# Eight-core LoRA chain: piece 4 split in three passes behind the low-rank product, piece 9 exact, rows ahead of t, another order in the down stage

## The chip, the cores and the metric

One Trainium2 chip, all eight NeuronCores, one launch. Each core computes one of the eight batch entries from its own copy of the weights' stream, without talking to the others. The metric is the device time of the slowest core in microseconds, the median of three runs.

## The reference

Four layers are added onto x, one after the other, per batch entry (128 x 512, float32). Layer 0 is a gated feed-forward block in which each of the three projections has a low-rank part chosen by an index; layers 1 to 3 are a low-rank product alone, a dense product with a low-rank part, and one with a bias as well.

```python
def lora_add(base, inp, A, B):                 # A, B picked by the entry's index, rank 16
    t = einsum('bri,bni->bnr', Ab, inp)
    return base + einsum('bor,bnr->bno', Bb, t) * 0.5
gate = lora_add(x @ W_gate.T, x, A_gate, B_gate)    # 512 -> 1376
up   = lora_add(x @ W_up.T,   x, A_up,   B_up)
act  = silu(gate) * up
x = x + lora_add(act @ W_down.T, act, A_down, B_down)
x = x + (x @ B1.T) @ A1.T                            # layer 1
x = x + x @ W2.T + 0.5 * (x @ A2) @ B2.T             # layer 2
x = x + x @ W3.T + bias + (x @ A3.T) @ B3.T          # layer 3
```

## The kernel before, in words

The weights come in 20 pieces of mostly 128 x 1024 floats (512 KB), in the order in which they are used: pieces 0 to 4 hold gate and up for the first 512 of the 1376 columns (chunk 0), 5 to 8 for the next 512 (chunk 1), 9 and 10 for the last 352 (chunk 2, two tiles of the contraction in each, 1408 columns a piece), 11 to 15 the down projection, 16 and 17 layer 2, 18 and 19 layer 3. SyncE issues them all from one queue. Pieces 11 to 19 go into the places of pieces 2 to 10 and wait until those have been used (`piece`, L273).

A product with a weight piece is made in one of two ways. *Exact* (`gu_exact`, L587): a plain float32 matmul from the raw piece `w_raw`, which the profile shows as two weight loads and two records per matmul. *Split* (`gu_split`, L599, `pair`, L648): ScalarE copies the piece to the fp32r type (high half, `unit_hi`, L341), VectorE subtracts to get the rest (low half, `unit_lo`, L458), both into `w_hl`; TensorE then makes three fp32r passes, high and low half of x with the high half of the weight (`w_part` 0), and the high half of x with the low half of the weight (`w_part` 1). The list EXACT (L49) says which pieces are exact: 0 to 5.

The low-rank part of gate and up: GpSimd gathers the rows of A by index (`gu_a`) and of B (`gu_b`). VectorE copies A into three blocks (`a_copies`, L462, `gu_a_cols`), TensorE multiplies them with x (the low-rank product, L688 to L690, 96 x 128), ScalarE scales it to t (L387), VectorE makes the middle block of t the rest (L519). The rows of B are brought into three blocks per chunk: ScalarE the first (`gu_b_hi`, L355), VectorE the second and third (`gu_b_rest`, L472). `gate_up_lora(c)` (L615) adds t times these rows to the banks of chunk c.

Then per chunk: ScalarE silu(gate), VectorE times up (`product`), TensorE transposes to `act` in four tiles of 128 (`act_transpose`, L624), ScalarE and VectorE split it (`act_hi_part`, `act_lo_part`). The down stage multiplies act with pieces 11 to 15 (`down_pair`), makes the down low-rank product in three parts (`down_low`, L634), whose sum ScalarE copies into the last rows of `act_tail` (L413), and an exact tail matmul that adds that and the last 96 rows. What follows (x transposed, layers 1 to 3) is not touched.

The order on each engine is written out by hand; every engine works its list strictly in that order, and a semaphore wait holds up all that stands behind it. On ScalarE (L376 to L413) the copy of the two bias rows of layer 3 (L383) stands ahead of t; on VectorE (L501 to L542) the rest of the bias row (L513) stands ahead of `gu_a_cols`:

```python
            dve.wait_ge(bias_hi, 1)
            lo(l3_b_rows[ROWS:ROWS + 1, :], ...).then_inc(bias_ready, 1)
            a_copies("gu_a", gu_a_cols, gu_a_raw[:, :])
```

`keep_warm(n)` (L580) issues n matmuls on zeros while TensorE has nothing else to do.

## Time and profile before

| | us |
|---|---|
| median of three runs (lowest, highest) | 59.17 (58.68, 59.75) |
| the profiled execution, its own time | 58.81 |
| its span on the slowest core, core 7 | 56.9 |
| spans of the other cores | 55.4 to 56.5 |
| TensorE busy in the span, with matmuls | 49.0 |
| VectorE, ScalarE, GpSimd busy | 32.9, 29.8, 20.2 |

Times in the rows are microseconds from the start of the span of the core named. A busy TensorE is not one at its peak, since matmuls overlap and their ends are modelled; the starts are what to read. The weight loads have a line of their own (PEld). The DMA engines are full from about 3 to 39 us and move 11.9 MB.

### The profile page before, as it was taken

The numbers are of one execution on the slowest core, as the hardware profiler recorded it, in microseconds if no ns is written. First come the engines' busy times: TensorE is split into PE (matmuls) and PEld (weight loads), VectorE is DVE, ScalarE is ACT, GpSimd is POOL, SyncE is SP. The second block draws the span as 40 slices with busy tenths as digits, with TensorE's granted clock in tenths as the row PEclk, the third lists the DMA queues.
The fourth block names the chain that finished last, engine by engine and source line by source line (L and its number), as shares of the span: only waits on it lengthen the run. The fifth ranks groups of instructions, "written<-read, shape, count | busy, mean of one in ns | idle before, by whom it ended". The sixth has DMA issues, their size and how long they took to land.

```text
span 56.9 us, 817 instructions; the slowest of 8 cores (55.4 to 56.9 us)
## 1 busy us (share of the span) xinstructions
PE 49.0 (86%) x299; PEld 38.8 (68%) x299; DVE 32.9 (58%) x55; ACT 29.8 (52%) x56; POOL 20.2 (35%) x22
## 2 busy tenths in 40 slices
PE   1985998792999969999999999988999999899920
PEld 1963854130844637857999999957887999699700
DVE  3002043102069999969989997599626735787310
ACT  1800044000199493599199862939668839941320
POOL 4000860000000078669898820491593570000000
PEclk9999999999999999999999999999999999999999
DMA  0299889999999998999999999994000000000022
GB/s 0 43 332 201 279 317 297 314 303 252 335 403 350 343 344 279 336 341 324 335 314 295 292 303 323 375 340 190 14 0 12 0 0 6 0 0 0 0 86 98
DMA packets 3799, 11.91 MB, mean 209 GB/s; under 512 B 674, under 2 KB 946, under 8 KB 3796
## 3 DMA queue, kind: packets, MB, share of 16 engines
q1 hardware_dynamic: 3332, 11.15, 61.5%
q0 software_dynamic: 320, 0.71, 4.3%
q8 instruction: 2, 0.03, 0.2%
q10 hardware_dynamic: 144, 0.01, 0.2%
q14 instruction: 1, 0.01, 0.1%
HBM read 11.60 MB, written 0.26 MB: 209 GB/s over the span
## 4 chain that ended last, share of the span: by engine, by line
PE 45%; DMA 22%; DVE 14%; ACT 9%; issue 4%; ACTq 0%
PE banks L573 40%; DMA gu_a_raw<-gu_a,index 14%; DMA index_parts_sb<-index_parts 8%; DVE w_hl L456 6%; ACT w_hl L339 4%; DVE gu_b_rows L456 3%; PE banks L672 3%; PE banks L630 2%; DVE gu_b_rows L475 2%; ACT act_hl L339 1%; ACT out_nat L339 1%; DVE gu_a_cols L465 1%; ACT x_nat L339 1%; ACT t_gate L387 1%; DVE t_gate L519 1%
## 5 line engine op out<-in xcount | busy, mean ns | idle before, releaser
L456 DVE TENSOR_TENSOR w_hl<-w_raw,w_hl 128x512 fp32r<-128x512 f32 (+2 forms) x19 | 19.2, 1039 | 2.9 <-ACT w_hl L339 2.8
L573 PE MATMUL banks<-w_hl,x_hl 128*128 128x256 f32 (+2 forms) x90 | 16.9, 325 | 0.7 <-DVE w_hl L456 0.5
L339 ACT ACTIVATE w_hl<-w_raw 128x512 fp32r<-128x512 f32 (+2 forms) x19 | 15.8, 856 | 0.2 <-DMA w_raw<-down_pairs 0.2
L573 PEld LDWEIGHTS banks<-w_hl,x_hl 128*128 128x128 f32 x90 | 13.3, 189 | 2.4 <-DVE w_hl L456 1.3
L573 PE MATMUL banks<-w_raw 128*128 128x512 f32 x20 | 9.8, 613 | 1.3 <-DMA w_raw<-piece 0.8
L573 PE MATMUL banks<-w_hl,act_hl 128*128 128x256 f32 x60 | 7.9, 286 | 0.0
L573 PE MATMUL banks<-warm 128*128 128x256 f32 x32 | 6.8, 357 | 1.2 <-DVE warm L501 1.2
L573 PEld LDWEIGHTS banks<-w_hl,act_hl 128*128 128x128 f32 x60 | 7.5, 190 | 0.1
L573 PEld LDWEIGHTS banks<-w_raw 128*128 128x128 f32 x20 | 3.4, 189 | 5.2 <-issue 2.4
L573 PEld LDWEIGHTS banks<-warm 128*128 128x128 f32 x32 | 5.4, 242 | 1.7 <-DVE warm L501 1.2
L300 POOL DMA_INDIRECT down_a_raw<-down_a,index x1 | 1.7, 1749 | 12.2 <-DMA w_raw<-gu 12.2
L300 POOL DMA_INDIRECT l_a_raw<-l_a,index x3 | 4.7, 1583 | 1.2 <-DMA w_raw<-gu 0.7
L328 POOL CAST l_b_rows<-l_b_rows 32x512 fp32r<-32x512 f32 x4 | 2.5, 631 | 6.6 <-ACT l_b_rows L339 6.6
L329 POOL TENSOR_TENSOR l_b_rows<-l_b_raw,l_b_rows 32x512 fp32r<-32x512 f32 x3 | 4.1, 1381 | 0.2
L387 ACT ACTIVATE t_gate<-banks,index_parts_sb 96x128 fp32r<-96x128 f32 x1 | 0.4, 363 | 6.0 <-PE banks L573 6.0
L339 ACT ACTIVATE act_hl<-banks 128x512 fp32r<-128x512 f32 (+1 forms) x3 | 1.6, 526 | 2.8 <-PE banks L630 2.8
L300 POOL DMA_INDIRECT l_b_raw<-l_b,index x2 | 2.8, 1410 | 0.5 <-issue 0.5
L339 ACT ACTIVATE x_hl<-w_raw 128x512 fp32r<-128x512 f32 x1 | 0.6, 630 | 4.5 <-DMA w_raw<-piece 4.5
L339 ACT ACTIVATE l_b_rows<-l_b_raw 32x512 fp32r<-32x512 f32 (+1 forms) x4 | 2.5, 618 | 1.0 <-DMA l_b_raw<-l_bias 1.0
L300 POOL DMA_INDIRECT gu_a_raw<-gu_a,index x1 | 1.1, 1140 | 4.3 <-DVE index L508 4.3
L465 DVE COPY gu_a_cols<-gu_a_raw 128x384 f32<-128x384 f32 x1 | 0.4, 361 | 3.7 <-DMA gu_a_raw<-gu_a,index 3.7
L505 DVE TENSOR_TENSOR index_scaled<-index_parts_sb 128x9 int32<-128x9 int32 x1 | 0.2, 170 | 3.7 <-DMA index_parts_sb<-index_parts 3.7
(70 smaller groups left out, 56.0 us busy)
## 6 DMA issues: line engine op xcount, KB each, us to landing
w_raw<-gu SPq DMA_DIRECT2D x7, 512.0 KB, 12.2
w_raw<-down_pairs SPq DMA_DIRECT2D x5, 512.0 KB, 13.8
w_raw<-l_w SPq DMA_DIRECT2D x4, 512.0 KB, 13.3
w_raw<-gu SPq DMA_DIRECT2D x2, 704.0 KB, 16.1
w_raw<-piece SPq DMA_DIRECT2D x1, 448.0 KB, 5.9
w_raw<-piece SPq DMA_DIRECT2D x1, 320.0 KB, 4.1
out<-out_nat SPq DMA_DIRECT2D x2, 128.0 KB, 1.7
w_raw<-down_tail SPq DMA_DIRECT2D x1, 192.0 KB, 14.2
```

Source lines behind the costliest of these rows:

```text
L300: nc.gpsimd.indirect_dma_start(out=dst, out_offset=None, in_=tables[name], in_offset=bass.IndirectOffsetOnAxis(ap=index[0:ROWS_OF[name], a ...
L328: nc.gpsimd.tensor_copy(rows[block * BLOCK:(block + 1) * BLOCK, :], high).then_inc(l_rows_ready, 1)
L329: nc.gpsimd.tensor_tensor(rows[(copies + 1) * BLOCK:(copies + 2) * BLOCK, :], raw, high, ALU.subtract).then_inc(l_rows_ready, 1)
L339: return nc.scalar.activation(dst, src, ACT.Copy)
L387: nc.scalar.activation(t_gu[w][:, :], low("gu", slice(0, ROWS)), ACT.Copy, scale=gu_scale[w]).then_inc(t_hi, 1)
L456: return nc.vector.tensor_tensor(dst, src, hi.bitcast(F32), ALU.subtract)
L465: nc.vector.tensor_copy(cols[:, :, :, :], v).then_inc(cols_copied, 1)
L475: nc.vector.tensor_copy(gu_b_chunk(gu_b_rows, slice(BLOCK, 2 * BLOCK), c), raw).then_inc(b_copied, 1)
L519: nc.vector.scalar_tensor_tensor(out=t_gu[w][mid, :], in0=low("gu", mid), in1=t_gu[w][mid, :].bitcast(F32), scalar=gu_scale[w][mid, :], op ...
L573: return nc.tensor.matmul(dst, stationary, moving, start=start, stop=True, skip_group_check=True)
L630: last = nc.tensor.transpose(banks[0:cols, ACT_T, tile(j)], act_nat[:, f * P:f * P + cols], identity[:, :])
L672: last = nc.tensor.matmul(banks[:, bank, tile(i)], x_nat[:, tile(2 * h + i)], identity[:, :], is_transpose=True, start=(i == 0), stop=True ...
```

## The change

Piece 4 goes from the exact to the split pieces; its high half is made on ScalarE ahead of the bias rows, its low half on VectorE behind `gu_a_cols`, and TensorE takes it right behind the low-rank product. The rows of B of chunks 0 and 1 are made ahead of t on both engines, those of chunk 2 later. Piece 9 becomes exact, so its halves go. TensorE takes the first passes of piece 6 ahead of the low-rank part of chunk 1. In the down stage the transposes of chunk 2 and the low-rank parts move up, piece 13 and 14 back, on TensorE, and piece 14's halves move behind the last part of act on ScalarE and VectorE. The warm-up matmuls are 14 and 7 instead of 12 and 10.

```diff
--- before.py
+++ after.py
@@ -46,12 +46,12 @@
 GATE0_AT, UP0_AT = 0, 1024
 
 
-EXACT = C0 + [5]
+EXACT = [0, 1, 2, 3, 5, 9]
 OVER = {11: 2, 12: 3, 13: 4, 14: 5, 15: 6, 16: 7, 17: 8, 18: 9, 19: 10}
 RAW_AT = [RAW_GU[n] if n not in OVER else RAW_GU[OVER[n]] for n in range(PIECES)]
 
 
-SPLIT = [n for n in C1 if n not in EXACT] + C2 + DOWN + W2 + W3
+SPLIT = [4] + [n for n in C1 if n not in EXACT] + [n for n in C2 if n not in EXACT] + DOWN + W2 + W3
 SPLIT_AT = {n: sum(PIECE_COLS[m] for m in SPLIT[:i]) for i, n in enumerate(SPLIT) if n not in W2 + W3}
 SPLIT_COLS = SPLIT_AT[15] + 1024
 SPLIT_AT |= {n: 1024 * i for i, n in enumerate(W2 + W3)}
@@ -379,21 +379,22 @@
             act.wait_ge(w_landed[0], 16)
             act.wait_ge(w_landed[1], 16)
             copy(x_hl[:, 0, :], x_raw(0, KT)).then_inc(x_hi, 1)
+            unit_hi(4, None)
             act.wait_ge(bias_landed, 16)
             copy(l3_b_rows[ROWS:L3_ROWS, :], l3_b_raw[ROWS:L3_ROWS, :]).then_inc(bias_hi, 1)
+            for c in range(2):
+                gu_b_hi(c)
             act.wait_ge(low_done, LOW_N["gu"])
             act.wait_ge(index_landed, 16)
             for w in range(2):
                 nc.scalar.activation(t_gu[w][:, :], low("gu", slice(0, ROWS)), ACT.Copy,
                                      scale=gu_scale[w]).then_inc(t_hi, 1)
-            for c in range(CHUNKS):
-                gu_b_hi(c)
             unit_hi(6, None)
             silu(0)
             unit_hi(7, None)
             unit_hi(8, None)
+            gu_b_hi(2)
             act_hi_part(0, CHUNK_TILES[0])
-            unit_hi(9, None)
             silu(1)
             unit_hi(10, None)
             act_hi_part(1, CHUNK_TILES[1])
@@ -402,10 +403,10 @@
             silu(2)
             a_hi("down_a", down_a_cols, down_a_raw[:, 0:(FT - 1) * RANK], RANK)
             unit_hi(13, None)
-            unit_hi(14, None)
             act.wait_ge(act_transposed, CHUNKS)
             copy(act_tail[0:TAIL, :], banks[0:TAIL, ACT_T, tile(2)]).then_inc(act_tail_ready, 1)
             act_hi_part(2, CHUNK_TILES[2][:2])
+            unit_hi(14, None)
             b_hi_rows(gathered["l1_b"], l1_b_rows[0:BLOCK, :], l1_b_raw[:, :])
             unit_hi(15, 0)
             unit_hi(15, 1)
@@ -513,20 +514,21 @@
             lo(l3_b_rows[ROWS:ROWS + 1, :], l3_b_raw[ROWS:ROWS + 1, :],
                l3_b_rows[ROWS:ROWS + 1, :]).then_inc(bias_ready, 1)
             a_copies("gu_a", gu_a_cols, gu_a_raw[:, :])
+            unit_lo(4, None)
             mid = slice(BLOCK, 2 * BLOCK)
+            for c in range(2):
+                gu_b_rest(c)
             dve.wait_ge(t_hi, T_HI_N["up"])
             for w in range(2):
                 nc.vector.scalar_tensor_tensor(
                     out=t_gu[w][mid, :], in0=low("gu", mid), in1=t_gu[w][mid, :].bitcast(F32),
                     scalar=gu_scale[w][mid, :], op0=ALU.mult, op1=ALU.subtract).then_inc(t_ready, 1)
-            for c in range(CHUNKS):
-                gu_b_rest(c)
             unit_lo(6, None)
             product(0)
             unit_lo(7, None)
             unit_lo(8, None)
             act_lo_part(0, CHUNK_TILES[0])
-            unit_lo(9, None)
+            gu_b_rest(2)
             product(1)
             unit_lo(10, None)
             act_lo_part(1, CHUNK_TILES[1])
@@ -535,8 +537,8 @@
             product(2)
             a_lo("down", down_a_cols, down_a_raw[:, 0:(FT - 1) * RANK], RANK)
             unit_lo(13, None)
+            act_lo_part(2, CHUNK_TILES[2][:2])
             unit_lo(14, None)
-            act_lo_part(2, CHUNK_TILES[2][:2])
             a_copies("l1_a", l1_a_cols, l1_a_raw[:, :])
             unit_lo(15, 0)
             unit_lo(15, 1)
@@ -590,6 +592,12 @@
                     last = mm(gate_bank(0), x_raw(0), w_raw[:, GATE0_AT:GATE0_AT + HID], start=True)
                 elif n == 1:
                     last = mm(up_bank(0), x_raw(0), w_raw[:, UP0_AT:UP0_AT + HID], start=True)
+                elif n in C2:
+                    w = raw_piece(n)
+                    for i in range(2):
+                        k, at = 2 * C2.index(n) + i, 2 * i * CHUNK_W[2]
+                        for dst, col in ((gate_bank(2), at), (up_bank(2), at + CHUNK_W[2])):
+                            last = mm(dst, x_raw(k), w[:, col:col + CHUNK_W[2]], start=(k == 0))
                 else:
                     c, k, w = (0, n - 1, raw_piece(n)) if n in C0 else (1, n - C1[0], raw_piece(n))
                     mm(gate_bank(c), x_raw(k), w[:, 0:HID], start=(k == 0))
@@ -597,9 +605,9 @@
                 last.then_inc(exact_used, 1)
 
             def gu_split(n, w_part):
-                c = 1 if n in C1 else 2
+                c = 0 if n in C0 else 1 if n in C1 else 2
                 width = CHUNK_W[c]
-                tiles = [C1.index(n)] if c == 1 else [2 * C2.index(n), 2 * C2.index(n) + 1]
+                tiles = {0: [n - 1], 1: [n - C1[0]], 2: [2 * (n - C2[0]), 2 * (n - C2[0]) + 1]}[c]
                 if w_part:
                     pe.wait_ge(w_lo, UNIT_N[(n, None)])
                 else:
@@ -674,9 +682,9 @@
                 last.then_inc(signal, 1)
 
             pe.wait_ge(warm_zeroed, 1)
-            keep_warm(12)
+            keep_warm(14)
             gu_exact(0)
-            keep_warm(10)
+            keep_warm(7)
             gu_exact(1)
             pe.wait_ge(identity_ready, 1)
             for k in range(KT):
@@ -688,32 +696,32 @@
             for k in range(KT):
                 last = mm(low("gu", slice(0, ROWS)), three_blocks(gu_a_cols, k), x_raw(k), start=(k == 0))
             last.then_inc(low_done, 1)
-            gu_exact(4)
+            pe.wait_ge(x_lo, X_N["x"])
+            gu_split(4, 0)
+            gu_split(4, 1)
             gu_exact(5)
             gate_up_lora(0)
+            gu_split(6, 0)
             gate_up_lora(1, last=False)
-            pe.wait_ge(x_lo, X_N["x"])
-            gu_split(6, 0)
             gu_split(6, 1)
             gu_split(7, 0)
             act_transpose(0)
             gu_split(7, 1)
             gu_split(8, 0)
             gu_split(8, 1).then_inc(gate_up_done, 1)
-            gu_split(9, 0)
-            gu_split(9, 1)
+            gu_exact(9)
             act_transpose(1)
             gu_split(10, 0)
             gu_split(10, 1)
             gate_up_lora(2)
             down_pair(11)
             down_pair(12)
-            down_pair(13)
             act_transpose(2)
             down_low(0)
             down_low(1)
+            down_pair(13)
+            down_low(2)
             down_pair(14)
-            down_low(2)
             pe.wait_ge(tail_landed, 16)
             pe.wait_ge(gathered["down_b"], 16)
             pe.wait_ge(down_t_ready, 1)
```

The start of ScalarE's list, as a difference: `w_hl<-w_raw 128x1024` is a high half (piece 4 the first, piece 6 the last of these rows), `l_b_rows<-l_b_raw 2x512` the bias rows.

```order
 L378 ACTIVATE scratch<-scratch 128x1
 L339 ACTIVATE x_hl<-w_raw 128x512
+L339 ACTIVATE w_hl<-w_raw 128x1024
 L339 ACTIVATE l_b_rows<-l_b_raw 2x512
-L387 ACTIVATE t_gate<-banks,index_parts_sb 96x128
-L387 ACTIVATE t_up<-banks,index_parts_sb 96x128
 L339 ACTIVATE gu_b_rows<-gu_b_raw 32x512 x2
-L339 ACTIVATE gu_b_rows<-gu_b_raw 32x352
+L390 ACTIVATE t_gate<-banks,index_parts_sb 96x128
+L390 ACTIVATE t_up<-banks,index_parts_sb 96x128
 L339 ACTIVATE w_hl<-w_raw 128x1024
```

The high half of piece 4 now stands ahead of the bias rows, and two copies of B's rows ahead of t.

VectorE over the same stretch, before: `l_b_rows 1x512` is the rest of the bias row.

```order
L456 TENSOR_TENSOR x_hl<-w_raw,x_hl 128x512
L456 TENSOR_TENSOR l_b_rows<-l_b_raw,l_b_rows 1x512
L465 COPY gu_a_cols<-gu_a_raw 128x384
L519 SCALAR_TENSOR_TENSOR t_gate<-banks,index_parts_sb,t_gate 32x128
L519 SCALAR_TENSOR_TENSOR t_up<-banks,index_parts_sb,t_up 32x128
L475 CAST gu_b_rows<-gu_b_raw 32x512
L456 TENSOR_TENSOR gu_b_rows<-gu_b_raw,gu_b_rows 32x512
```

and now:

```order
L457 TENSOR_TENSOR x_hl<-w_raw,x_hl 128x512
L457 TENSOR_TENSOR l_b_rows<-l_b_raw,l_b_rows 1x512
L466 COPY gu_a_cols<-gu_a_raw 128x384
L457 TENSOR_TENSOR w_hl<-w_raw,w_hl 128x1024
L476 CAST gu_b_rows<-gu_b_raw 32x512
L457 TENSOR_TENSOR gu_b_rows<-gu_b_raw,gu_b_rows 32x512
```

The bias row and the column copy keep their places; the low half of piece 4 and four instructions on B's rows moved in ahead of t.

TensorE from the low-rank product on, before (`w_raw` exact, `w_hl,x_hl` split):

```order
L573 MATMUL banks<-w_raw,gu_a_cols 96x128 x4
L573 MATMUL banks<-w_raw 128x512 x4
L573 MATMUL banks<-gu_b_rows,t_gate 128x512
L573 MATMUL banks<-gu_b_rows,t_up 128x512
L573 MATMUL banks<-gu_b_rows,t_gate 128x512
L573 MATMUL banks<-gu_b_rows,t_up 128x512
L573 MATMUL banks<-w_hl,x_hl 128x512 x10
```

and now:

```order
L575 MATMUL banks<-w_raw,gu_a_cols 96x128 x4
L575 MATMUL banks<-w_hl,x_hl 128x512 x6
L575 MATMUL banks<-w_raw 128x512 x2
L575 MATMUL banks<-gu_b_rows,t_gate 128x512
L575 MATMUL banks<-gu_b_rows,t_up 128x512
L575 MATMUL banks<-w_hl,x_hl 128x512 x4
L575 MATMUL banks<-gu_b_rows,t_gate 128x512
```

Six split matmuls of piece 4 stand where two exact ones stood, and four of piece 6 between the two low-rank parts.

## Rows read from the trace of the kernel before

**Rows 1.** The view of the cores, slowest core: span and mean granted clock.

```profile
core 7: 56.9 us, clock 1.000
```

**Rows 2.** Chain of waits of core 7, in order of time: start, duration, what.

```profile
5.75 8.05 DMA gu_a_raw<-gu_a,index
...
14.24 1.13 PE banks L573 x8
...
28.27 6.58 PE banks L573 x50
...
41.14 0.44 PE banks L672 x2
```

**Rows 3.** Timeline of TensorE, core 7: start, duration, operation, count, idle before.

```profile
11.23 1.98 PE L573 MATMUL banks<-w_raw 128*128 128x512 f32 x4 [0.40 <-DMA w_raw<-gu]
...
15.20 3.60 PE L573 MATMUL banks<-w_raw 128*128 128x512 f32 x8
...
19.66 1.08 PE L573 MATMUL banks<-w_hl,x_hl 128*128 128x512 f32 x4
21.20 1.66 PE L573 MATMUL banks<-w_hl,x_hl 128*128 128x512 f32 x6 [0.46 <-DVE w_hl L456]
...
23.06 4.78 PE L573 MATMUL banks<-w_hl,x_hl 128*128 128x512 f32 x20
...
28.03 2.18 PE L573 MATMUL banks<-w_hl,x_hl 128*128 128x352 f32 x12
...
38.62 1.10 PE L573 MATMUL banks<-w_raw,act_tail 128*128 128x256 f32 x4 [0.45 <-ACT act_tail L413]
```

**Rows 4.** Timeline of ScalarE and VectorE, core 7, in order of time.

```profile
8.78 0.62 ACT L339 ACTIVATE l_b_rows<-l_b_raw 2x512 fp32r<-2x512 f32 x1 [0.98 <-DMA l_b_raw<-l_bias]
...
9.44 0.69 DVE L456 TENSOR_TENSOR l_b_rows<-l_b_raw,l_b_rows 1x512 fp32r<-1x512 f32 x1 [0.91 <-ACT l_b_rows L339]
...
13.83 0.36 DVE L465 COPY gu_a_cols<-gu_a_raw 128x384 f32<-128x384 f32 x1 [3.70 <-DMA gu_a_raw<-gu_a,index]
...
16.68 0.42 DVE L475 CAST gu_b_rows<-gu_b_raw 32x512 fp32r<-32x512 f32 x1
...
17.13 0.68 DVE L456 TENSOR_TENSOR gu_b_rows<-gu_b_raw,gu_b_rows 32x512 fp32r<-32x512 f32 x1
17.34 1.04 ACT L339 ACTIVATE w_hl<-w_raw 128x1024 fp32r<-128x1024 f32 x1
...
25.24 1.63 DVE L456 TENSOR_TENSOR w_hl<-w_raw,w_hl 128x1408 fp32r<-128x1408 f32 x1 [0.50 <-ACT w_hl L339]
```

**Rows 5.** Piece 4's issue and landing: cores 7, 3, 0; then TensorE of core 3.

```profile
2.95 0.44 SPq L279 DMA_DIRECT2D w_raw<-gu  x1
w_raw<-gu SPq DMA_DIRECT2D x1, 512.0 KB, 9.8
...
w_raw<-gu SPq DMA_DIRECT2D x1, 512.0 KB, 10.6
...
w_raw<-gu SPq DMA_DIRECT2D x1, 512.0 KB, 9.5
...
8.99 3.70 PE L573 MATMUL banks<-w_raw 128*128 128x512 f32 x8
```

**Rows 6.** End of core 5, then core 7: last matmul, then stretch with granted clock.

```profile
52.87 0.28 PE L573 MATMUL banks<-l_b_rows,t_l 98*128 98x256 f32 x1
...
54.50:55.00 0.50, 0.00 (x0) 0.00 (x0) 0.00 (x0) 0.00 (x0) 0.00 (x0) 0.75 0.66 227
...
54.04 0.28 PE L573 MATMUL banks<-l_b_rows,t_l 98*128 98x256 f32 x1
...
56.00:57.00 1.00, 0.00 (x0) 0.00 (x0) 0.00 (x0) 0.00 (x0) 0.00 (x0) 1.00 0.03 8
```

**Rows 7.** Warm-up matmuls between pieces 0 and 1: core 7, then core 5.

```profile
5.46 1.75 PE L573 MATMUL banks<-warm 128*128 128x256 f32 x10
...
5.45 2.46 PE L573 MATMUL banks<-warm 128*128 128x256 f32 x10
```

## The prediction, made before the changed kernel was run

> **What bounds the kernel now.** I read the views from the outside in. The view of the cores comes first: the slowest is core 7 with a span of 56.9 us, and the eight lie within 1.5 us, so whatever makes one core late sets the time [rows 1]. The chain of waits of core 7, in order of time, shows where its span is made. The gather of the gate/up A rows, issued at 5.75, takes 8.05 us, TensorE's low-rank product follows at 14.24, and from 28.27 on nearly every link is TensorE up to the end of the down stage at 41.14, where the first transposes of x stand [rows 2]. Behind 41.14 the change touches nothing. So two numbers decide: when the low-rank product starts (I call it S, 14.24 here), and how long TensorE then needs to 41.14, which is 26.90 us.
>
> The timeline of TensorE on core 7 shows how tight this second stretch is [rows 3]. Pieces 2 and 3 end at 11.23 plus 4 x 0.43 = 12.95, and TensorE then pauses 1.3 us for the gathered columns. From S on the large gaps are few: it could have gone on at about 20.5 (the four split matmuls at 19.66 last 0.86) and waits until 21.20 for VectorE's low half of piece 6, it loses some 0.9 us around piece 9 between 24.9 and 27.7, and it loses 0.45 us at 38.62 for the copy of the down low-rank product.
>
> **The change, part by part.** All on core 7 and against its own execution: 58.81 us, of which 56.9 are the span and 1.9 lie around it. This execution is 0.36 us under the median of the three runs, 59.17.
>
> 1. Piece 4. Exact, a piece of 1024 columns costs eight weight loads and records at steps of 0.43 us, (3.60 - 0.59)/7 in the group of eight of 128x512 at 15.20, but that group is two pieces, so one is 4 x 0.43 = 1.71 us. Split, it is six matmuls at about 0.22 (the four at 19.66 last 1.08 with one tail of some 0.4), 1.3 us. TensorE gains 0.4 [rows 3]. The split adds 1.04 us on ScalarE and some 1.2 on VectorE (1.63 for 1408 columns). Both have nothing else in hand there (VectorE is idle for 3.7 us ahead of the column copy, ScalarE from the bias copy until t), so as work it is hidden [rows 4].
>
> 2. Its place in the queues is not hidden. ScalarE now waits for piece 4 ahead of the copy of the bias rows. VectorE's bias row waits for that copy, and gu_a_cols stands behind the bias row. Before, all of this was over by 10.13 [rows 4]. Piece 4 lands at 2.95 + 9.8 = 12.75 on core 7, at 2.96 + 10.6 = 13.56 on core 3 and at 2.89 + 9.5 = 12.39 on core 0 [rows 5]. Behind the landing stand in a row: piece 4 on ScalarE 1.04, bias 0.62, bias on VectorE 0.69, columns 0.36, together 2.71, and about 0.04 net for the handovers [rows 4]. So S becomes the landing of piece 4 plus 2.75: 15.5 on core 7 (1.26 later), 16.3 on core 3 and 15.15 on core 0. The late gather, which made core 7 the slowest, no longer decides; the late piece 4 does.
>
> 3. Rows ahead of t. On VectorE the low half of piece 4 starts at S and takes 1.2, two pairs of rows take 1.17 each ([rows 4]: cast at 16.68, subtraction to 17.81), and the two t instructions 0.6: t is ready at S + 4.15. TensorE needs 0.96 + 1.3 + 1.71 = S + 4.0 for its part ahead of it, a wait of 0.15. The rows of B have landed by then: before, their cast ran at 16.68 without a wait, and VectorE gets to them at S + 1.2 = 16.7. Then follow 0.43 + 0.86 + 0.43 + 0.43 + 0.86 us of matmuls and the transposes with their 0.6, so the next part starts at S + 7.75. Before it started at 23.06 = S + 8.82 [rows 3]. Gain 1.07.
>
> 4. Piece 9. Split it was 12 matmuls of 352 columns at 0.165, 2.0 us, and TensorE waited about 0.9 us around it. Exact it is eight records of 704 instead of 1024 columns at 0.43 x 352/512 = 0.30, 2.4 us, an estimate from the wider form. From S + 7.75 come 1.72 us of pieces 7 and 8, 2.4 of piece 9 and 0.45 of transposes: piece 10 starts at S + 12.3 against 28.03 = S + 13.79 [rows 3]. The gain so far is 1.5 (nearest rows give 1.2 to 1.7, as the 352 form may carry an overhead of 0.1 per matmul). VectorE loses 1.63 of work there [rows 4] and gets 0.88 of rows back, and its product stands ready some 1 us before TensorE leaves piece 9, so this cover holds.
>
> 5. Down stage. The low-rank product now ends ahead of pair 14, so the 0.45 us at 38.62 goes [rows 3]: ScalarE's copy has 1.5 us of pair 14 as cover, and what stands ahead of it on ScalarE (pieces 14 and 15) ends 0.8 us before TensorE needs it. Gain 0.4.
>
> 6. Warm-ups. Two more in front and three fewer behind lie in waits for pieces 1 and 2: nothing, at worst 0.4, as TensorE waits again at 11.23. SyncE's waits move by under 1 us, and its transfers land some 13 us after issue behind others: nothing.
>
> Sum: TensorE needs 26.90 - 1.5 - 0.4 = 25.0 from S. The down stage ends at 15.5 + 25.0 = 40.5 on core 7, 0.65 earlier, but at 16.3 + 25.0 = 41.3 on core 3, 0.15 later than the slowest before. At an unchanged clock that is 58.81 + 0.15 = 58.96. The gain of 1.9 is eaten by the start.
>
> 7. The pause. TensorE now stands still from the end of piece 3 to S: 12.95 to 15.5 on core 7, 2.55 us, and on core 3 from 8.99 + 8 x 0.43 = 12.43 to 16.3, 3.9 us [rows 5]. Before, it was 1.3 on core 7. The end of the run shows what a still TensorE does: on core 5 the last matmul ends at 53.15 and the granted clock falls to its lower level (2.4 to 1.2 GHz) at 54.75, 1.6 us later (0.75 over the half microsecond from 54.5 is half of it at 0.5); on core 7 it had not fallen at 57, 2.7 us after 54.32 [rows 6]. So pauses of 2.5 to 3.9 us on eight cores will bring it down on several, and the slowest core counts. How long it stays down is read at the start: matmuls of 256 columns go at 0.23 us on core 5 (ten in 2.46 with one tail) where core 7 has 0.15 or less at the same time, although the granted column says 1.00 there, so I trust the pace. Counted from the first warm-up at 1.19, core 7 was at full pace by about 5.4 and core 5 only by about 7: 4.2 to 5.8 us [rows 7]. Half pace over such a stretch of dense work costs half of it, 2.1 to 2.9; the lower bound is 0 (no fall) and, if all but one core escape, it lands on a core with 0.65 in hand. I take 2.1, the nearer to the row of core 7: 58.96 + 2.1 = **61.1 us**.
>
> The Trainium skill, page "TensorE: Matmul & The Clock Gate", section "Why this matters for your kernels", asks for no idle gap of over about 3 us between bursts of matmuls. By that rule core 3 falls and core 7 does not, and the sum stays 61.1. The row of core 5 shows a fall after 1.6 us, so here the trace is stricter than the rule.
>
> **Rivals.** *No fall.* The pause stays harmless, as on core 7's end over 2.7 us. Then late start and saved work cancel: 59.0, between 58.4 and 59.6 by how piece 4 lands. For it: core 7 kept its clock through its end and through its pause of 1.3 us. Against: core 5's end, and pauses twice as long on all eight. *The gain stays.* If S hardly moves, because piece 4 lands early on all cores (12.4 as on core 0) and the gather late, as on core 7, the end comes at 15.15 + 25.0 = 40.15, 1.0 earlier, and with less overhead in piece 9 and an S near the gather 57.6. It decides where the latest piece 4 lands before 12.5; three of the rows read show 12.4, 12.75, 13.6, so the slowest rarely obeys. *Longer at half pace.* The clock falls on the core with the latest start and stays down for the 5.8 us of core 5, which costs 2.9, and the latest piece 4 lands 0.5 us later than here: 58.96 + 2.9 + 0.5 = 62.4. *The split gives nothing because ScalarE lags* would be seen as waits for the high halves of pieces 7 and 8; ScalarE has them 0.1 to 0.4 us before TensorE asks, worth at most 0.3, inside each case.
>
> **How the numbers follow.** 0.54 for the forecast (60.4 to 61.9 by itself), 0.29 for no fall, 0.08 for the gain, 0.09 for the longer one. 2% of 59.17 is 1.18 us, about what a measurement of this kernel can tell from no change: 57.99 and 60.35. Slower holds nearly all of the forecast and the longer case, less a little under 60.35: 0.59. Same holds no fall and that little: 0.33. Faster 0.08. The range leaves out about one in ten on each side: 58.3 to 62.4.
>
> **What would show it.** Step 2: gu_a_cols starts 2.3 us or more after piece 4's landing on every core, behind a bias row at 14 us or later. Steps 3 to 5: from S to the first transposes of x 25.0 us on a core at full clock, no wait ahead of the down tail. Step 7: a granted clock under 1.00 between 14 and 22 us on some cores, and exact matmuls of piece 5 at steps of 0.85 rather than 0.43 there. I am wrong if the granted clock holds on all cores, or if the columns are copied as early as before.

## The result and the profile after

The changed kernel takes 63.17 us (median of 4 runs, 62.66 to 63.75), the kernel before 58.92 on the same chip (58.56 to 59.75). The ratio is 1.075, 95% interval 1.068 to 1.082: slower, and by 4.25 us where the forecast had 1.9. The 61.1 us and even the 62.4 us at the top of the range were too low. (Of five kernels below, the profiled execution had one die in a slower state; of these the cores of the other die are read, and a ratio compares executions without that state alone.)

The profiled execution took 62.66 us. The view of its cores: the slowest is now core 6, and only two cores kept a granted clock of 1.00.

```profile
core 3: 57.3 us, clock 1.000
...
core 5: 58.6 us, clock 0.971
core 6: 60.7 us, clock 0.934
core 7: 58.3 us, clock 1.000
```

The chain of waits of core 6, in order of time (start, duration, what), answers to [rows 2]. The gather of the A rows is gone from it. In its place stands piece 4: its transfer until 13.18, then ScalarE's high half, the bias rows on ScalarE and on VectorE, and only then the columns.

```profile
2.88 10.28 DMA w_raw<-gu
13.18 1.06 ACT w_hl L339
14.26 0.63 ACT l_b_rows L339
14.92 0.69 DVE l_b_rows L457
15.64 0.37 DVE gu_a_cols L466
16.01 0.04 issue
16.05 10.32 PE banks L575 x32
```

From the landing to the low-rank product (S) are 2.87 us, and they are 2.87 us on core 0 too (13.51 to 16.38).

The timeline of TensorE on core 6 (start, duration, operation, count, idle before) answers to [rows 3]. Six split matmuls of piece 4 take 2.91 us where core 3 needs 1.64 for the same six, and the four exact ones of piece 5 take 2.64 where a full pace gives 1.88: this is TensorE at its lower clock.

```profile
16.05 2.02 PE L575 MATMUL banks<-w_raw,gu_a_cols 128*96 128x128 f32 x8 [3.19 <-DVE gu_a_cols L466]
17.73 2.91 PE L575 MATMUL banks<-w_hl,x_hl 128*128 128x512 f32 x6
20.43 2.64 PE L575 MATMUL banks<-w_raw 128*128 128x512 f32 x4
```

Stretches of core 6 say the same in the column before the last two (granted clock 0.50 means 1.2 GHz). It is at 0.85 in the mean while TensorE stands still, at 0.50 in the two stretches behind, and back at 1.00 from 22.5 on. The means put the fall at about 15.1 us and the rise at about 22.

```profile
12.87:16.05 3.18, 0.00 (x0) 0.00 (x0) 1.10 (x3) 2.82 (x4) 0.00 (x0) 0.85 1.01 321
16.05:19.00 2.95, 2.94 (x11) 2.75 (x12) 2.83 (x5) 0.90 (x4) 0.00 (x0) 0.50 1.01 328
19.00:21.00 2.00, 2.00 (x5) 1.38 (x5) 1.94 (x4) 0.67 (x1) 0.42 (x1) 0.50 0.98 333
21.00:22.50 1.50, 1.50 (x4) 0.55 (x3) 0.35 (x1) 0.00 (x0) 1.20 (x2) 0.68 0.96 323
22.50:43.84 21.34, 21.34 (x143) 18.44 (x142) 17.43 (x22) 14.91 (x25) 9.77 (x10) 1.00 0.78 255
```

Behind the down stage there is something that the prediction did not have. TensorE's timeline on core 7, a core at full clock:

```profile
41.58 0.44 PE L680 MATMUL banks<-identity,x_nat 128*128 128x128 f32 x2
...
43.06 0.44 PE L680 MATMUL banks<-identity,x_nat 128*128 128x128 f32 x2 [0.92 <-DVE x_nat L500]
```

The second transposes of x wait 0.91 to 0.93 us for VectorE's copy, on every core; before, only core 1 waited (0.50).

The execution is best read by three numbers of each core, all from TensorE's timeline: S; from S to the first transposes of x; from there to the end of the last product. For the kernel before on its slowest core, 7, they are 14.24, 26.90 and 13.18; for the changed one on core 6, 16.05, 27.79 and 14.15. The differences are +1.81, +0.89 and +0.97, together 3.67 of the 3.8 us between the spans. The middle one is two things: on cores 3 and 7, at full clock, it is 25.13 and 25.11, so the work became 1.8 us shorter and the clock took 2.7 back on core 6. The spans and clocks of the other three executions say the same: in all four the slowest core is one with a mean granted clock of 0.934 to 0.936, while most others that fell have 0.963 to 0.972.

### The profile page after: what moved, and what is told of

Its sections match the earlier page's. It is cut to its first block, busy times and chain, and to the rows that moved or that the text cites. A ratio compares the mean times of both kernels' runs of the same rounds, so it can differ in the third digit from the quotient of the medians.

```text
span 60.7 us, 811 instructions; the slowest of 8 cores (57.3 to 60.7 us)
## 1 busy us (share of the span) xinstructions
PE 51.2 (84%) x296; PEld 41.1 (68%) x296; DVE 33.8 (56%) x55; ACT 29.6 (49%) x56; POOL 18.1 (30%) x22
## 4 chain that ended last, share of the span: by engine, by line
PE 48%; DMA 17%; DVE 15%; ACT 9%; issue 3%; SPq 3%; ACTq 0%
PE banks L575 44%; DMA w_raw<-gu 17%; DVE w_hl L457 10%; ACT w_hl L339 5%; SPq L279 3%; PE banks L680 2%; PE banks L638 2%; DVE l_b_rows L457 1%; DVE l_a_cols L466 1%; ACT l_b_rows L339 1%; DVE l_a_cols L457 1%; ACT out_nat L339 1%; ACT x_nat L339 1%; DVE gu_a_cols L466 1%; DVE x_nat L500 1%
## 5 line engine op out<-in xcount | busy, mean ns | idle before, releaser
L339 ACT ACTIVATE w_hl<-w_raw 128x512 fp32r<-128x512 f32 (+2 forms) x19 | 15.5, 840 | 5.8 <-DMA w_raw<-gu 5.8
L575 PE MATMUL banks<-w_raw 128*128 128x512 f32 (+1 forms) x24 | 11.6, 608 | 0.8 <-DMA w_raw<-gu 0.7
L575 PEld LDWEIGHTS banks<-w_raw 128*128 128x128 f32 x24 | 4.9, 217 | 5.0 <-issue 1.9
L328 POOL CAST l_b_rows<-l_b_rows 32x512 fp32r<-32x512 f32 x4 | 3.8, 960 | 11.0 <-ACT l_b_rows L339 10.9
L575 PE MATMUL banks<-w_raw,gu_a_cols 128*96 128x128 f32 x8 | 2.0, 434 | 3.2 <-DVE gu_a_cols L466 3.2
L457 DVE TENSOR_TENSOR l_b_rows<-l_b_raw,l_b_rows 1x512 fp32r<-1x512 f32 x1 | 0.7, 687 | 6.8 <-ACT l_b_rows L339 6.8
L575 PEld LDWEIGHTS banks<-w_raw,gu_a_cols 128*96 128x96 f32 x8 | 1.7, 276 | 4.0 <-DVE gu_a_cols L466 4.0
L361 ACT ACTIVATE act_nat<-banks 128x512 f32<-128x512 f32 (+1 forms) x3 | 1.6, 549 | 5.2 <-PE banks L575 5.2
L300 POOL DMA_INDIRECT l_a_raw<-l_a,index x3 | 3.1, 1044 | 2.2 <-DMA w_raw<-gu 1.6
L484 DVE TENSOR_TENSOR act_nat<-banks,act_nat 128x512 f32<-128x512 f32 (+1 forms) x3 | 1.9, 632 | 3.1 <-ACT act_nat L361 3.1
L680 PE MATMUL banks<-identity,x_nat 128*128 128x128 f32 x8 | 1.8, 301 | 1.1 <-DVE x_nat L500 0.9
```

What stands on the lines that cost most here:

```text
L300: nc.gpsimd.indirect_dma_start(out=dst, out_offset=None, in_=tables[name], in_offset=bass.IndirectOffsetOnAxis(ap=index[0:ROWS_OF[name], a ...
L328: nc.gpsimd.tensor_copy(rows[block * BLOCK:(block + 1) * BLOCK, :], high).then_inc(l_rows_ready, 1)
L339: return nc.scalar.activation(dst, src, ACT.Copy)
L361: nc.scalar.activation(act_nat[:, CHUNK_0[c]:CHUNK_0[c] + CHUNK_W[c]], gate_bank(c), ACT.Silu).then_inc(silu_done, 1)
L457: return nc.vector.tensor_tensor(dst, src, hi.bitcast(F32), ALU.subtract)
L484: nc.vector.tensor_tensor(act_nat[:, at], up_bank(c), act_nat[:, at], ALU.mult).then_inc(product_done, 1)
```

## The experiments

All results first; the ranges are over the cores of the profiled execution, the last two columns are the median time and the ratio to the kernel before on the same chip, with its 95% interval. Since the chips differ, ratios are to be compared, not times. A kernel with a dash has too few executions that count for a ratio (x_copy_first and pool_small one in all, hi14_only two), and its time is not to be set beside the others.

```
kernel                 S            S to transp.  to the end   us      ratio
before                 12.65-14.24  26.81-27.51   13.17-13.72  58.92
changed                15.43-16.47  25.11-27.79   14.13-14.15  63.17   1.075 (1.068-1.082)
bias_first             12.68-15.72  25.75-27.66   13.71-14.15  60.06   1.010 (0.996-1.025)
warm_in_pause (0-3)    15.93-16.95  25.12-25.13   14.14-14.16  62.83   -
warm_26                15.97-17.66  24.90-25.14   14.13-14.15  61.66   1.040 (1.031-1.049)
warm_12_10             16.14-17.19  26.16-27.86   14.12-14.15  63.48   1.074 (1.047-1.101)
before_split4          15.64-17.11  26.94-28.60   13.17-13.20  63.44   1.078 (1.071-1.085)
halves14_back          16.52-17.67  25.12-27.55   13.16-13.19  62.80   1.059 (1.025-1.093)
hi14_only (4-7)        16.05-17.39  25.13-27.51   13.17-13.19  62.69   -
bias_h14               12.90-14.08  26.14-27.87   13.17-13.19  59.56   1.011 (1.000-1.022)
p4_exact_h14           12.64-15.04  25.31-27.72   13.17-13.78  58.91   0.991 (0.985-0.996)
before_down            12.62-13.61  26.39-27.52   13.17-13.78  58.63   0.996 (0.992-1.000)
p4_exact (0-3)         13.26-15.75  25.29-26.11   13.80-14.14  59.39   -
no_piece9 (0-3)        12.82-14.26  25.44-26.56   13.17-13.18  58.02   -
x_copy_first           16.06-17.64  25.11-27.96   13.32-14.01  62.77   -
pool_small             16.09-17.63  25.12-27.54   13.16-13.18  62.85   -
p4_exact_x             12.64-13.89  26.00-27.62   13.57-13.99  59.12   0.993 (0.988-0.999)
before_down_x (0-3)    13.21-14.48  26.32-27.42   13.18-13.94  59.31   0.995 (0.989-1.000)
```

**The start.** My theory was that the place of piece 4's high half in ScalarE's queue makes S late.

```diff
-            unit_hi(4, None)
             act.wait_ge(bias_landed, 16)
             copy(l3_b_rows[ROWS:L3_ROWS, :], ...)
+            unit_hi(4, None)
```

> The changed kernel with one instruction moved: ScalarE copies the bias rows ahead of piece 4's high half, not behind it. Theory (queue place): the bias copy runs when its rows have landed (about 9 us), VectorE's bias rows and gu_a_cols follow the gather as in the kernel before, and the low-rank product starts at 14.1 to 14.5 us on core 7 instead of 16.47. TensorE then pauses 1.2 us or less ahead of it, or again for a few tenths at piece 4's low half; the granted clock stays 1.00 on all cores up to the down stage. From the changed kernel 1.8 us of late start and, on the slowest core, 2.7 us of half pace go: about 58.3 us (57.9 to 58.9), ratio to the kernel before 0.985 to 1.00. Rival 1 (fewer warm-ups ahead of piece 1, not the pause, bring the clock down): the start comes back, the fall stays on about six cores: 60.5 to 61.3 us. Rival 2 (piece 4's landing holds the product for another reason): start still at 15.5 to 16.5 us, time 62.5 to 63.5.

S came back to 12.7 to 13.7 us on seven cores and the clock held on them, so the queue's place is the cause of the late start. On the eighth, core 5, the transfer of piece 3 was late: TensorE stood still for 2.12 us ahead of that piece, its granted clock fell to 0.50, and S was 15.72. The time was forecast too low, though: 60.06, not 58.3, a ratio of 1.010 where 0.985 to 1.00 was expected. From S to the transposes most cores needed 26 to 27.7 us, not 25.1. Timelines of core 6 in this kernel show why, TensorE's and, for the landing of piece 4, one line of ScalarE:

```profile
14.25 1.06 ACT L339 ACTIVATE w_hl<-w_raw 128x1024 fp32r<-128x1024 f32 x1 [4.14 <-DMA w_raw<-gu]
...
13.71 1.11 PE L575 MATMUL banks<-w_raw,gu_a_cols 128*96 128x128 f32 x8 [0.74 <-DVE gu_a_cols L466]
15.45 1.90 PE L575 MATMUL banks<-w_hl,x_hl 128*128 128x512 f32 x6 [0.62 <-ACT w_hl L339]
17.18 1.88 PE L575 MATMUL banks<-w_raw 128*128 128x512 f32 x4
19.58 0.50 PE L575 MATMUL banks<-gu_b_rows,t_gate 96*128 96x512 f32 x1 [0.52 <-DVE t_up L523]
```

TensorE, now early, waits for piece 4's high half and then for t, which VectorE makes only behind piece 4's low half and two pairs of rows. Piece 4 landed at 14.25 here, and the rows' product starts at 19.58: 5.33 us later. On all eight cores but core 2 (5.91) that distance is 5.33 to 5.38. The late x copy is still in this kernel too, so that it needs 13.7 to 14.15 us behind the transposes instead of 13.2. Split and with the rows ahead of t, everything behind piece 5 hangs on piece 4's landing, wherever the bias stands.

The opposite test puts that one edit into the kernel before:

```diff
-EXACT = C0 + [5]
+EXACT = [0, 1, 2, 3, 5]
...
+            unit_hi(4, None)
             act.wait_ge(bias_landed, 16)
...
             a_copies("gu_a", gu_a_cols, gu_a_raw[:, :])
+            unit_lo(4, None)
```

> The kernel before with piece 4 alone made a split piece: its high half on ScalarE ahead of the bias rows and its low half on VectorE behind gu_a_cols, as in the changed kernel; all else as before. Theory: this one edit makes the loss. The low-rank product starts 2.87 us behind piece 4's landing (15.4 to 17.5 us), TensorE stands still some 3 us, the clock falls on most cores; 26.5 us at full clock from start to the last transposes, 1.5 to 2.7 more where it fell; 13.2 us behind them: 62.3 us (61.5 to 63.3), ratio 1.045 to 1.075. Rival (the loss needs the other edits too): 59.5 to 60.5 us.

The ratio is 1.078 (1.071 to 1.085), just above the forecast's 1.045 to 1.075: splitting piece 4 alone makes a loss as large as the whole change. The other edits together do not move the ratio. By the profiles they save up to 1.8 us between S and the transposes and cost 0.97 behind them; the 0.8 us left over do not show between the two ratios, and why is open. And split by itself piece 4 gains nothing on TensorE: on the four cores that were at full pace from S on (1, 3, 4, 7) the stretch is 26.94 to 26.99, before it was 26.90 on core 7. Core 7 shows where the shorter passes go, into waits for VectorE, which has piece 4's low half to do first. The first of these waits is new, the second was 0.46 us before [rows 3]:

```profile
21.99 0.47 PE L575 MATMUL banks<-gu_b_rows,t_gate 96*128 96x512 f32 x1 [0.21 <-DVE gu_b_rows L457]
...
24.14 1.66 PE L575 MATMUL banks<-w_hl,x_hl 128*128 128x512 f32 x6 [0.51 <-DVE w_hl L457]
```

**The clock.** The pause was filled with products whose results nobody reads, 20 and then 26 of them, the second time because 20 left up to 2.3 us of pause (on core 6, with 2.26 us of it, the clock still fell):

```diff
+            keep_warm(20)
             pe.wait_ge(cols_copied, COPIED_N["gu"])
```

> The changed kernel with 20 warm-up products more, right ahead of TensorE's wait for gu_a_cols; nothing else moves. Theory (the pause brings the clock down): the products fill the pause of 3.0 to 3.3 us, the low-rank product still starts at 15.4 to 16.5 us, the granted clock is 1.00 on every core in 15 to 22 us, and the time is the changed kernel's 63.0 less the 1.7 to 2.7 us that the half pace cost: 60.2 to 61.2 us, ratio to the kernel before about 1.03. Rival (the clock falls because of the ten and more microseconds of short warm-ups ahead, or on a schedule of its own): clock 0.50 for some 3.4 us as before on six cores, time 63 us.

> The changed kernel with 26 warm-up products (20 before) right ahead of TensorE's wait for gu_a_cols. Theory: TensorE's idle time there is below 1.5 us on all or nearly all cores, the granted clock stays 1.00 from 12 to 22 us, 25.1 us from the low-rank product's start to the last transposes on every core; start at 15.4 to 17.5 us as in the changed kernel; 60.3 to 61.3 us, ratio 1.02 to 1.045. Rival (the clock costs nothing in the end, since later waits swallow it): ratio 1.06 or more.

With 20, cores 0 to 3 needed 25.12 or 25.13 us from S at a granted clock of 1.00; a pause of 0.3 to 1.1 us was left to them. With 26, all eight kept the clock at 1.00 from 9 to 54 us. TensorE on core 4:

```profile
13.19 3.67 PE L575 MATMUL banks<-warm 128*128 128x256 f32 x26
16.94 1.11 PE L575 MATMUL banks<-w_raw,gu_a_cols 128*96 128x128 f32 x8
```

The ratio of 1.040 (1.031 to 1.049) against 1.075 prices the clock at 3.5%, 2.1 us, although S was a little later here (15.97 to 17.66), by the landing of piece 4. Its time of 61.66 stands 0.4 over what I had given, the interval reaches the forecast's 1.045 and lies far from the rival's 1.06. The other explanation, the change in the warm-ups, was tried by itself:

```diff
-            keep_warm(14)
+            keep_warm(12)
             gu_exact(0)
-            keep_warm(7)
+            keep_warm(10)
```

> The changed kernel with 12 and 10 warm-ups again instead of 14 and 7. Theory (the pause ahead of the low-rank product decides on the clock, the warm-ups do not): start, falls of the clock and time stay: 63.0 us within 0.5, ratio 1.06 to 1.08. Rival (three warm-ups fewer between piece 0 and piece 1 let the clock fall): clock 1.00 on all or nearly all cores at 15 to 22 us and 60.5 to 61.2 us.

Nothing came back: 63.48 us, a ratio of 1.074, and the clock fell on seven cores; the eighth, core 7, had only 1.23 us of idle time ahead of S. The warm-ups in front do not decide.

**The 0.97 us behind the down stage.** VectorE's timeline on core 6 of the changed kernel:

```profile
37.53 0.42 DVE L457 TENSOR_TENSOR act_hl<-banks,act_hl 128x256 fp32r<-128x256 f32 x1 [0.29 <-ACT act_hl L339]
38.48 1.23 DVE L457 TENSOR_TENSOR w_hl<-w_raw,w_hl 128x1024 fp32r<-128x1024 f32 x1 [0.52 <-ACT w_hl L339]
39.62 0.77 DVE L466 COPY l_a_cols<-l_a_raw 128x384 f32<-128x384 f32 x1
40.31 2.38 DVE L457 TENSOR_TENSOR w_hl<-w_raw,w_hl 128x512 fp32r<-128x512 f32 x2
42.61 0.69 DVE L457 TENSOR_TENSOR l_a_cols<-l_a_raw,l_a_cols 128x128 fp32r<-128x128 f32 x1
43.23 1.69 DVE L457 TENSOR_TENSOR w_hl<-w_raw,w_hl 128x512 fp32r<-128x512 f32 x2
```

Piece 14's low half (38.48) now stands behind the activation's part, which itself waits for the transposes, and it idles 0.52 us more for ScalarE. The copies behind it are slow. Set against the first transposes of each execution, the l1_a copy starts 4.22 us ahead of them (39.62 and 43.84), where on core 7 of the kernel before it started 5.01 ahead (36.13 and 41.14): 0.79 late by its place. From its start to the end of the last two halves are 5.30 us instead of 4.52: 0.78 more. The lines of before:

```profile
36.13 0.35 DVE L465 COPY l_a_cols<-l_a_raw 128x384 f32<-128x384 f32 x1
36.82 2.37 DVE L456 TENSOR_TENSOR w_hl<-w_raw,w_hl 128x512 fp32r<-128x512 f32 x2 [0.34 <-ACT w_hl L339]
39.11 0.28 DVE L456 TENSOR_TENSOR l_a_cols<-l_a_raw,l_a_cols 128x128 fp32r<-128x128 f32 x1
39.36 1.29 DVE L456 TENSOR_TENSOR w_hl<-w_raw,w_hl 128x512 fp32r<-128x512 f32 x2
41.18 0.42 DVE L499 COPY x_nat<-banks 128x256 f32<-128x256 f32 x1 [0.52 <-PE banks L573]
```

VectorE had 0.53 us of slack there before its x copy; with 1.57 us more it is 1.04 us late. Putting both halves of piece 14 back:

```diff
             unit_hi(13, None)
+            unit_hi(14, None)
             act.wait_ge(act_transposed, CHUNKS)
...
+            unit_lo(14, None)
             act_lo_part(2, CHUNK_TILES[2][:2])
-            unit_lo(14, None)
```

> The changed kernel with piece 14's halves where they were: the high half right behind piece 13's on ScalarE, the low half ahead of the activation's low part of chunk 2 on VectorE. Theory (VectorE's late copies make the second transposes of x wait): TensorE's wait of 0.91 to 0.93 us at the second transposes falls to 0.1 to 0.3 us on every core, and the time falls by 0.6 to 0.9 us to 62.2 us (61.9 to 62.6), ratio 1.05 to 1.065. Rival (the lateness comes from the work ahead of it, the gu_b rows and piece 4's halves, not from piece 14): the wait stays 0.8 us or more and the time stays 63.0 us within 0.3.

The wait is gone on all eight cores (13.16 to 13.19 us to the end, before 13.18), so this is the cause of the 0.97 us. The ratio is 1.059, inside the forecast's 1.05 to 1.065, but its interval (1.025 to 1.093) is too wide to price the wait. The time, 62.80 us, is above the expected 61.9 to 62.6: in the profiled execution piece 4 landed 0.5 to 2.2 us later than in that of the changed kernel on seven cores, S with it. Then ScalarE's half alone:

> The changed kernel with piece 14's high half alone put back (on ScalarE right behind piece 13's); its low half stays behind the activation's low part of chunk 2 on VectorE. Theory (VectorE is late by its idle time of 0.5 us in front of the low half, which waits for ScalarE, and by the copies that then run beside GpSimd's): the idle time of 0.5 us goes and the wait at the second transposes falls from 0.92 to 0.2 to 0.5 us. Rival (only the order on VectorE itself counts): the wait stays at 0.9 us.

The idle time went, and with it the whole wait, more than forecast: on core 4 the l1_a copy and the first two halves stayed slow (0.77 and 2.37 us), but the l2_a part was back at 0.28. What makes them slow was tested by taking most of GpSimd's work there away (32 of 512 columns copied and subtracted, the rest set to zero early):

```diff
-  nc.gpsimd.tensor_copy(rows[..., :], high)
+  nc.gpsimd.tensor_copy(rows[..., 0:32], high[:, 0:32])
```

> The changed kernel with GpSimd's copies and subtractions of the low-rank rows on 32 of their 512 columns (the other columns are zero, so these layers' low-rank terms are left out there); VectorE's work is unchanged. Theory (0.4 of the 1.0 us by which VectorE is later comes from running beside GpSimd, 0.6 from piece 14's low half standing behind the activation's part): VectorE's l1_a copy goes from 0.77 to 0.35 to 0.45 us, the l2_a low part from 0.69 to 0.28, two 128x512 halves from 1.69 to 1.29, and the wait at the second transposes falls to 0.0 to 0.5 us. Rival (no contention, the long copies have another cause): durations and the wait of 0.92 us stay.

VectorE of core 0 in this kernel, same instructions:

```profile
36.54 1.23 DVE L465 TENSOR_TENSOR w_hl<-w_raw,w_hl 128x1024 fp32r<-128x1024 f32 x1 [0.52 <-ACT w_hl L347]
37.69 0.37 DVE L474 COPY l_a_cols<-l_a_raw 128x384 f32<-128x384 f32 x1
37.98 1.34 DVE L465 TENSOR_TENSOR w_hl<-w_raw,w_hl 128x512 fp32r<-128x512 f32 x2
39.24 0.28 DVE L465 TENSOR_TENSOR l_a_cols<-l_a_raw,l_a_cols 128x128 fp32r<-128x128 f32 x1
39.44 1.28 DVE L465 TENSOR_TENSOR w_hl<-w_raw,w_hl 128x512 fp32r<-128x512 f32 x2
```

The idle 0.52 is still there, but the four groups behind it take 3.03 us from start to end instead of 5.30, and the wait at the transposes is gone on all cores. The kernel before has part of that contention as well (2.37 for the first two halves on core 7); the changed one adds 0.42, 0.41 and 0.40 on the copy, the l2_a part and the last two halves, because these now fall beside GpSimd's rows (less than their sum shows as delay, as VectorE idled 0.34 us in front of the first two halves before). So taking the contention away, with the halves of piece 14 where the change put them, is enough to end the wait, and so is putting them back. No run takes the place alone away: with both halves back the copy is at 0.43 and the last two halves at 1.28 (core 0), so that the contention went with it. The third way, the copy of x one place earlier on VectorE:

```diff
+            x_copy("down")
             unit_lo(16, 1)
-            x_copy("down")
```

> The changed kernel with VectorE's copy of x (down stage) one place earlier, ahead of piece 16's second low half instead of behind it. Theory (the second transposes wait for that copy because VectorE is a little over 1 us late): the copy comes one low half of 128x512 (0.69 to 0.85 us) earlier, the wait falls from 0.92 to 0.1 to 0.4 us, and from the first transposes to TensorE's last product 13.3 to 13.5 us instead of 14.15. Rival (something else holds the transposes): 14.15 us stays.

13.32 to 13.34 us on six cores (two, whose granted clock was 0.81 from 22 us on, 14.0), as forecast: it is that copy which the transposes wait for.

**Are the gains real?** Without the split of piece 4, only gains should be left.

```diff
-EXACT = [0, 1, 2, 3, 5, 9]
+EXACT = C0 + [5, 9]
```

> The changed kernel with piece 4 exact again (no halves of it on ScalarE and VectorE) and piece 14's halves where they were; the rows ahead of t, piece 9 exact, the second pair ahead of silu and the down stage's new order stay. Theory (piece 4's halves in front of gu_a_cols make the late start and the pause; everything behind is a gain): the low-rank product starts at 12.7 to 14.3 us as in the kernel before, no clock falls at 12 to 22 us, from that start to the last transposes of x 25.5 us (25.12 as measured, 0.4 more for the exact piece 4), from there to TensorE's last product 13.2 us: 1.4 us less than the kernel before, about 57.5 us, ratio 0.97 to 0.985. Rival (the rows ahead of t cost as much as they bring when the product starts early, since VectorE must do 2.2 us of rows first): a wait for t of 0.5 us or more and a ratio of 0.99 to 1.00.

0.991 (0.985 to 0.996): faster than before, but by some 0.55 us, where I had expected 1.4. The rival had 0.99 to 1.00 from a wait for t, and it has its part. S is early and no clock falls at 12 to 22 us, but TensorE waits for t (0.29 to 0.57 us on cores 1, 3, 4 and 6) and then, on five cores, for the activation's low part ahead of the low product of tile 2 (0.58 to 1.16 us). On core 6, TensorE's and ScalarE's timelines:

```profile
18.51 0.50 PE L573 MATMUL banks<-gu_b_rows,t_gate 96*128 96x512 f32 x1 [0.46 <-DVE t_up L521]
...
33.40 1.06 ACT L339 ACTIVATE w_hl<-w_raw 128x1024 fp32r<-128x1024 f32 x1 [0.84 <-DMA w_raw<-down_pairs]
34.37 0.25 ACT L339 ACTIVATE act_tail<-banks 96x128 f32<-96x128 f32 x1
34.52 0.37 ACT L339 ACTIVATE act_hl<-banks 128x256 fp32r<-128x256 f32 x1
...
36.20 0.40 PE L573 MATMUL banks<-act_hl,down_a_cols 128*32 128x128 f32 x4 [1.16 <-DVE act_hl L456]
```

ScalarE stands at piece 14, which lands at 33.40, and the activation's part behind it comes late. Core 0 of the same kernel had S at 15.04, some two microseconds after the others, and still reached the transposes at 40.35, earlier than four of them. That points at the transfers as the bound of the down stage on an early start. Two more kernels test that, one with piece 14's halves behind the activation's part (nothing waits behind the landing), one without the transfer of piece 9:

> The changed kernel with piece 4 exact again and nothing else: piece 14's halves stay behind the activation's parts of chunk 2. Theory (two bounds follow each other: the landing of piece 14 at 32 to 33.4 us holds ScalarE; with its high half behind the activation's part, the part no longer waits for that landing, but VectorE is late at the x copy): no wait at the low product of the activation's tile 2, last transposes of x at 38.6 to 39.6 us, the second of them 0.9 us late, 14.1 us to TensorE's last product: about 58.3 us, ratio 0.985 to 1.00, the same as with piece 14's halves put back (0.9905) within 0.01. Rival (piece 14's place does not matter when the start is early): last transposes at 40.4 us and the 0.9 us on top, ratio 1.00 to 1.01.

> The kernel with piece 4 exact and piece 14's halves put back, without the transfer of piece 9 (704 KB of 8.6 MB ahead of the down tail's): its exact products read piece 10's columns, so chunk 2 of gate and up is computed from other weights; the instructions are the same. Theory (with the early start, the transfers bound the down stage): pieces 10 to 14 land about 2 us earlier (704 KB at some 340 GB/s), ScalarE's waits for pieces 13 and 14 and TensorE's wait of 0.6 to 1.2 us ahead of the low product of tile 2 go, from the low-rank product's start to the last transposes of x 25.5 to 26.0 us instead of 27.0 to 27.7; 57.2 to 57.9 us, ratio 0.965 to 0.98. Rival (the waits come from the order of the engines' work, not from landings): the waits stay and the ratio is 0.99.

In p4_exact, cores 0 to 3 had no wait at the low product, 25.3 to 26.1 us from S, and the late x copy instead (13.8 to 14.1): one wait against the other, as the theory has it. In no_piece9 ScalarE's waits for pieces 13 and 14 and TensorE's wait ahead of the low product are gone and cores 0 to 3 take 25.4 to 26.6 us from S; a wait for t of 0.98 us stays on core 3. Both gave no ratio, so that the waits are shown and their price in time is not. Smaller parts:

> The kernel before with TensorE's order of the down stage alone: the third transposes and the low products of tiles 0 and 1 ahead of pair 13, pair 14 last. Theory: TensorE's wait of 0.45 us at the down stage goes and nothing else changes: ratio 0.992 (0.987 to 0.998). Rival (the time is given back at the x copies, by VectorE's lateness): the second transposes of x wait 0.4 us and the ratio is 1.00.

TensorE's wait for the copy of the down product went on all cores, but 0.15 to 0.68 us came in ahead of the low product of tile 2 on four and 0.26 to 0.58 at the second transposes on five: 0.996 (0.992 to 1.000), half of the 0.45 us, between theory and rival and not clear of no change.

> The changed kernel with the bias rows ahead of piece 4's high half and piece 14's halves where they were. Theory: the start of the low-rank product goes by the gather again, but t then waits for VectorE (piece 4's low half and two pairs of rows ahead of it), so that the second product of rows starts 5.3 us behind piece 4's landing; from there 21.0 us to the last transposes and 13.2 behind them, no wait at the second transposes. With landings at 13.3 to 14.2 us that is about 58.5 us, ratio 0.98 to 1.00. Rival (no bound by t): from the start of the product to the last transposes 25.1 us, and a ratio of 0.95 to 0.965.

The rows' product starts 5.33 us behind piece 4's landing on seven of eight cores, as forecast; on some cores 0.3 to 0.9 us of wait for piece 14 comes on top, and 1.011 (1.000 to 1.022) is a little above the forecast.

> The changed kernel with piece 4 exact and VectorE's x copy ahead of piece 16's second low half. Theory (start by the gather, down tail free of piece 14's landing, x copy no longer late): 25.3 to 26.6 us from the low-rank product's start to the last transposes, 13.2 to 13.4 us behind them; ratio 0.975 to 0.99, at or under the best so far (0.9905). Rival (transfers bound the down stage, so VectorE's place brings nothing): 0.99 to 1.00.

> The kernel before with TensorE's new order of the down stage and VectorE's x copy ahead of piece 16's second low half. Theory (in the run with the order alone the 0.45 us came back as 0.26 to 0.58 us of wait at the second transposes): that wait is below 0.1 us, 13.2 us behind the first transposes, ratio 0.985 to 0.995. Rival (the landing of piece 14 sets the down tail, and the 0.45 us moves there): ratio 0.995 to 1.00.

0.993 (0.988 to 0.999) and 0.995 (0.989 to 1.000). The first missed its forecast of 0.975 to 0.99: from S to the transposes it needed 26.0 to 27.6 us, not 25.3 to 26.6, which is its rival, the transfers as the bound. The second lies in its range, and the wait at the second transposes is gone on every core. These and p4_exact_h14 can't be told apart: the best version that the experiments point to is 0.5 to 1% under the kernel before, with piece 4 exact in each.

## Why the prediction was wrong

- **Steps 2 to 4 held as mechanism.** S is landing plus 2.87 (forecast 2.75), 15.43 to 16.47 us. From S at full clock 25.11 to 25.13 (forecast 25.0); piece 9 exact takes 2.37 us on core 7 (26.24 to 28.61; forecast 2.4), and piece 10 starts 12.49 us behind S (28.96; forecast 12.3). That the S of the sum, 16.3, came near the measured 16.05 was in part luck: it stood for core 3, where piece 4 now landed first (12.56) and S was 15.43, and core 7, forecast at 15.5, had 16.47. The landings changed places between the executions.
- **Step 1 was near as work and wrong as a gain.** The six passes take 1.46 us up to the next product on core 7 (17.34 to 18.80), where 1.3 was forecast and 1.71 is the exact form: 0.25 us, not 0.4. Alone even these turn into waits for VectorE (before_split4); only with the rows and the other edits does the stretch shorten.
- **Step 5 was the step that failed.** Its gain of 0.4 came: from piece 10 to the transposes 12.62 us on core 7 instead of 13.11. But it gave nothing to what else moved there. I asked whether TensorE gets its pieces in time, not who waits behind VectorE. Piece 14's halves, moved behind the activation's part, made VectorE 1.04 us late at the x copy, after all its slack of 0.53. "Behind 41.14 the change touches nothing" was the sentence that hid it, a term of 0 without a row behind it: +0.97 us, of which 0.91 to 0.93 us is TensorE's wait on every core.
- **Step 7 had the mechanism and too small a size, and failed second.** The pause brings the clock down, and filling it takes the cost away. But the cost comes in two sizes. On core 1 of the changed kernel the stretch from S is 26.58, 1.46 more than at full clock; on core 6, at half pace from about 15.1 to 22, it is 27.79, 2.7 more (27.86 on core 1 of warm_12_10). My 2.1 lies between them. The slowest core had the long size in all four executions, by its mean clock, so the upper end of my 0 to 2.9 was the one to take. That is the clock of the rival *Longer at half pace* (2.9 us); its other half, a landing 0.5 us later, did not come in the profiled execution.
- **The sum by terms**, forecast to measured on the slowest core of each: S 16.3 to 16.05 (-0.25), stretch at full clock 25.0 to 25.12 (+0.1), clock 2.1 to 2.7 (+0.6), behind the transposes 0 to 0.97 (+1.0): 1.4 of the 1.56 us between 61.1 and 62.66. The median, 63.17, lies another 0.5 us higher; the forecast too was built on one execution, 58.81, which lay 0.36 under the median of before.
- **Which core falls** did not follow the length of the pause. Core 3, for which a pause of 3.9 us was forecast, idled 1.15 us ahead of S and held; core 7 held over 3.29; core 5 fell with 2.57, and core 5 of bias_first with 2.12. The Trainium skill, page "TensorE: Matmul & The Clock Gate", section "Why this matters for your kernels", asks for no idle gap of over about 3 us. The falls after 2.12 and 2.57 us show that here shorter gaps were not safe either, and core 7 that a longer one need not bring a fall.
- **The rivals.** No fall would have given 59.0; warm_26, without a fall, took 61.66, since the late x copy and an S of up to 17.66 were not in it. *The gain stays* asked that the latest piece 4 lands before 12.5 us; the earliest of the eight landed at 12.56, the latest at 13.59. And the kernels with an early S kept 0.55 us at most (p4_exact_h14), with waits for t and at the low product in the place of the rest. *ScalarE lags* did not show: TensorE has no wait of 0.15 us or more from S to the transposes on any core. Step 6 held, as 12 and 10 warm-ups changed nothing.

## What to carry to other kernels

A piece of work put ahead of a small copy hands its own landing time to everything that the small copy releases: before moving it, list what stands behind it on that engine and who waits for that. Idle time that a change adds on TensorE is paid twice, once as a late start and once as a clock that falls on some of the eight cores, and the slowest core counts. When work moves later on one engine, follow that engine to the next place where another waits for it, also past the last edited line, and ask which bound comes next (here the weights' transfers) before counting saved TensorE work as time.
